# GpSimd waits for the first norm before its fills of ones, and the orders of all engines are drawn anew

### What is the reference?

```python
x = x + attention(layernorm(x), ctx, Wq, bq, Wk, bk, Wv, bv, Wo, bo)    # 16 heads, exact softmax
h = layernorm(x)
w = top2(softmax(h @ G))                     # 8 experts, the weights of the others are 0
out = sum_e w[e] * (silu(h @ gate[e].T) * (h @ up[e].T)) @ down[e].T    # 32 hidden units each
out = out + sum_e w[e] * (h @ loraA[e].T) @ loraB[e].T                  # rank 16
x = x + out
```

### What does the change do?

GpSimd now waits for n1:0, the normalised rows of the first batch, before it fills vaug with ones; the low weights and the rest come behind that fill. The constant matrix mean is set in the stage ident instead of ones, and the two stages that use it wait for ident. The lists of all five engines are new, with other banks; the sets of stages are the same.

```diff
--- before.py
+++ after.py
@@ -48,43 +48,43 @@
 
 ORDERS = {
     "tensor": """
-        k:0@0 xT:0@1 mean@2 q:0@1 v:0@3 k:1@0 xT:1@1 v:1@2 bias@3 max:0.0@4 max:0.1@6 max:0.2@0 q:1@3 v:2@2
-        max:0.3@4 max:0.4@0 max:0.5@6 xT:2@3 k:2@2 max:0.6@4 max:0.7@0 q:2@3 max:1.0@6 max:1.1@0 xT:3@2 mrow:0@4
-        k:3@5 max:1.2@6 max:1.3@2 q:3@4 max:1.4@0 attn:0.0@6 max:1.5@2 attn:0.1@0 max:1.6@6 attn:0.2@4 max:1.7@2
-        max:2.0@0 attn:0.3@6 u:0.0@4 mrow:1@5 attn:0.4@2 max:2.1@6 attn:0.5@0 u:0.1@4 attn:0.6@2 max:2.2@6
-        attn:0.7@0 u:0.2@4 attn:1.0@2 max:2.3@6 attn:1.1@0 u:0.3@4 attn:1.2@2 max:2.4@6 attn:1.3@0 u:1.0@5
-        max:2.5@2 attn:1.4@6 max:2.6@0 o:0@4 attn:1.5@2 max:2.7@0 attn:1.6@6 u:1.1@5 max:3.0@2 max:3.1@0 mrow:2@4
-        mlow@6 v:3@5 max:3.2@0 x2T:0@4 attn:1.7@6 max:3.3@2 u:1.2@5 attn:2.0@0 max:3.4@6 u:1.3@5 max:3.5@2
-        attn:2.1@0 attn:2.2@6 low:0@4 max:3.6@2 attn:2.3@0 u:2.0@5 attn:2.4@6 max:3.7@2 attn:2.5@0 u:2.1@5
-        attn:2.6@6 attn:2.7@2 mrow:3@4 glu:0.0@0 glu:0.1@1 o:1@4 attn:3.0@2 attn:3.1@6 u:2.2@5 attn:3.2@0
-        attn:3.3@2 u:2.3@5 u:3.0@6 attn:3.4@2 attn:3.5@4 attn:3.6@0 u:3.1@6 attn:3.7@2 x2T:1@7 o:2@4 low:1@5
-        lT:0@2 x2T:2@3 u:3.2@4 u:3.3@4 hT:0@0 glu:1.1@1 low:2@2 glu:1.0@3 lT:1@2 o:3@0 glu:2.0@1 x2T:3@0
-        glu:2.1@3 lT:2@2 hT:1@4 low:3@0 glu:3.1@4 down:0@1 hT:2@3 glu:3.0@5 lT:3@4 down:1@0 hT:3@1 down:2@5
-        down:3.1@4 down:3.0@5
+        k:0@0 xT:0@1 v:0@2 q:0@1 k:1@0 mean@2 v:1@1 xT:1@0 bias@3 max:0.0@4 max:0.1@6 max:0.2@0 q:1@2 v:2@3
+        max:0.3@0 max:0.4@4 max:0.5@6 xT:2@2 k:2@3 max:0.6@0 max:0.7@4 q:2@2 max:1.0@0 max:1.1@6 xT:3@3 mrow:0@4
+        k:3@5 max:1.2@2 max:1.3@0 q:3@4 max:1.4@2 attn:0.0@6 max:1.5@0 attn:0.1@2 max:1.6@6 attn:0.2@4 max:1.7@0
+        attn:0.3@2 max:2.0@6 u:0.0@4 mrow:1@5 attn:0.4@0 max:2.1@2 attn:0.5@6 u:0.1@4 attn:0.6@0 max:2.2@2
+        attn:0.7@6 u:0.2@4 attn:1.0@0 max:2.3@2 attn:1.1@6 u:0.3@4 attn:1.2@0 max:2.4@2 attn:1.3@6 u:1.0@5
+        max:2.5@0 max:2.6@2 attn:1.4@6 o:0@4 attn:1.5@0 max:2.7@2 attn:1.6@6 u:1.1@5 max:3.0@0 max:3.1@2 mrow:2@4
+        mlow@6 v:3@5 max:3.2@2 x2T:0@4 attn:1.7@0 max:3.3@6 u:1.2@5 attn:2.0@2 max:3.4@0 u:1.3@5 max:3.5@6
+        attn:2.1@2 attn:2.2@0 low:0@4 max:3.6@2 attn:2.3@6 u:2.0@5 attn:2.4@0 max:3.7@2 attn:2.5@6 u:2.1@5
+        attn:2.6@0 attn:2.7@2 mrow:3@4 glu:0.1@6 glu:0.0@4 o:1@7 attn:3.0@0 attn:3.1@2 u:2.2@5 attn:3.2@6
+        attn:3.3@0 u:2.3@5 u:3.0@2 attn:3.4@6 attn:3.5@4 attn:3.6@0 u:3.1@2 attn:3.7@6 x2T:1@3 lT:0@0 o:2@1
+        hT:0@2 low:1@3 u:3.2@0 u:3.3@0 x2T:2@1 glu:1.0@2 glu:1.1@3 low:2@0 lT:1@1 o:3@4 glu:2.0@5 x2T:3@4 hT:1@0
+        glu:2.1@1 low:3@4 glu:3.1@5 lT:2@4 glu:3.0@0 hT:2@1 down:0@2 down:1@3 hT:3@2 lT:3@0 down:2@1 down:3.1@0
+        down:3.0@1
     """,
     "scalar": """
-        c:0 wq bo qfill:1 wkh kfill:1 xTE:0 khi:0 wvh chi:2 qhi:0 n1:1 vE:0 wfh khi:1 xTE:1 kw:1 bp vE:1
-        n1:2 qhi:1 qw:1 vE:2 xTE:2 chi:3 n1:3 khi:2 kw:2 qhi:2 qw:2 mrE:0 xTE:3 khi:3 kw:3 qhi:3 e:0.0 qw:3
-        e:0.1-3 mrE:1 e:0.4-7 e:1.0-6 mrE:2 vE:3 x2hi:0 e:1.7 x2w:0 e:2.0-2 lowE:0 e:2.3-7 mrE:3 th:0.0 ex:0
-        th:0.1 e:3.0-1 e:3.3 e:3.2 e:3.4-5 x2hi:1 x2w:1 e:3.7 e:3.6 lowE:1 x2hi:2 x2w:2 lTE:0 ex:1 hTE:0 th:1.1
-        lowE:2 ex:2 th:1.0 th:2.0 lTE:1 x2w:3 th:2.1 hTE:1 lowE:3 ex:3 th:3.1 lTE:2 hTE:2 th:3.0 hTE:3 lTE:3
+        c:0 wq bo qfill:1 kfill:1 wvh khi:0 xTE:0 vE:0 n1:1 qhi:0 khi:1 kw:1 chi:2 wkh vE:1 xTE:1 chi:3 bp n1:3
+        n1:2 qhi:1 qw:1 vE:2 wfh xTE:2 khi:2 kw:2 qhi:2 qw:2 xTE:3 mrE:0 khi:3 kw:3 qhi:3 e:0.0 qw:3 e:0.1-3
+        mrE:1 e:0.4-7 e:1.0-6 mrE:2 vE:3 x2hi:0 e:1.7 x2w:0 e:2.0-2 lowE:0 e:2.3-6 mrE:3 e:2.7 th:0.1 ex:0 th:0.0
+        e:3.0-4 e:3.6 x2hi:1 e:3.5 x2w:1 lTE:0 e:3.7 lowE:1 hTE:0 ex:1 x2hi:2 x2w:2 th:1.0-1 lowE:2 lTE:1 th:2.0
+        ex:2 x2w:3 th:2.1 hTE:1 lowE:3 th:3.1 ex:3 th:3.0 hTE:2 lTE:2 hTE:3 lTE:3
     """,
     "vector": """
-        warm edge kfill:2 st1:0 kfill:0 n1:0 ws:0 st1:1 st1:2 klo:0 wsl:0 wfc qlo:0 bw:0 st1:3 mx:0.0 mx:0.2
-        mx:0.1 mx:0.3-5 mx:0.7 mx:0.6 mx:1.0-7 mx:2.0-1 uT:0.0 rd:0.0 mx:2.2 un:0.0 mx:2.3 uT:0.1 rd:0.1 mx:2.4
-        un:0.1 mx:2.5-6 x2:0 mx:2.7 uT:1.0 mx:3.1 wlc mx:3.0 mx:3.2-4 rd:1.0 mx:3.5 uT:1.1 mx:3.6 r1:0 rd:1.1
-        mx:3.7 st2:0 un:1.0 r2:0 un:1.1 uT:2.0 r3:0 rd:2.0 h:0.0-1 un:2.0 x2:1 st2:1 uT:2.1 rd:2.1 un:2.1 uT:3.0
-        rd:3.0 un:3.0 x2:2 st2:2 r1:1 r2:1 uT:3.1 rd:3.1 r3:1 un:3.1 h:1.1 r1:2 r2:2 h:1.0 r3:2 x2:3 st2:3 h:2.1
-        h:2.0 r2:3 r1:3 r3:3 wl:3 res:0 h:3.1 h:3.0 wh:3 res:1 res:2 res:3.1 res:3.0
+        warm edge kfill:2 st1:0 kfill:0 n1:0 st1:1 st1:3 klo:0 st1:2 ws:0 qlo:0 bw:0 wfc mx:0.0-7 wsl:0 mx:1.0-7
+        mx:2.0-1 uT:0.0 rd:0.0 mx:2.2 un:0.0 mx:2.3 uT:0.1 rd:0.1 mx:2.4 un:0.1 mx:2.5-6 x2:0 mx:2.7 uT:1.0
+        mx:3.1 mx:3.0 wlc mx:3.2-4 rd:1.0 mx:3.5 uT:1.1 mx:3.6 r1:0 rd:1.1 mx:3.7 st2:0 un:1.0-1 r2:0 uT:2.0
+        h:0.1 rd:2.0 r3:0 x2:1 st2:1 h:0.0 uT:2.1 rd:2.1 un:2.0-1 uT:3.0 rd:3.0 un:3.0 x2:2 st2:2 r1:1 r2:1 r3:1
+        uT:3.1 rd:3.1 un:3.1 h:1.0-1 r1:2 x2:3 r2:2 st2:3 h:2.0 r3:2 h:2.1 r2:3 r1:3 h:3.1 r3:3 wl:3 h:3.0 res:0
+        wh:3 res:1 res:2 res:3.1 res:3.0
     """,
     "gpsimd": """
-        qfill:0 qfill:2 earlier ident rs1:0 ones wkl rs1:1 wvl rs1:2 clo:2 klo:1 rs1:3 xo:1 qlo:1 xo:0 xo:3
-        clo:3 klo:2 xo:2 qlo:2 klo:3 wfl qlo:3 um:0.0 um:0.1 x2lo:0 um:1.0 um:1.1 rs2:0 um:2.0 wl:0 wh:0 rs2:1
-        um:2.1 um:3.0 x2lo:1 rs2:2 x2lo:2 um:3.1 wl:1 wh:1 wl:2 rs2:3 wh:2
+        earlier ident qfill:2 qfill:0 rs1:0 ones rs1:1 rs1:3 wvl rs1:2 klo:1 clo:2 wkl xo:0 qlo:1 clo:3 xo:1 xo:2
+        qlo:2 klo:2 xo:3 klo:3 qlo:3 wfl um:0.0 um:0.1 um:1.0 x2lo:0 um:1.1 rs2:0 wl:0 um:2.0 rs2:1 um:2.1 wh:0
+        um:3.0 x2lo:1 wl:1 um:3.1 rs2:2 x2lo:2 wh:1 rs2:3 wl:2 wh:2
     """,
     "sync": """
-        x:0 wk wf x:1 wv x:2 c:1 c:2 c:3 x:3 wo ks0:0 ks1:0 qs0:0 qs1:0 ks1:1 wd qs0:1 ks0:1 qs1:1 qs0:2 ms:0
-        ks1:2 qs1:2 ks0:2 ms:1 qs1:3 ks1:3 qs0:3 ks0:3 ms:2 ms:3 out:0 out:1 out:3.1 out:2 out:3.0
+        x:0 wk x:1 wv x:3 wf x:2 c:2 c:1 wo ks0:0 ks1:0 c:3 qs0:0 qs1:0 ks0:1 wd ks1:1 qs0:1 qs1:1 ks0:2 ms:0
+        qs1:2 ks1:2 qs0:2 ms:1 qs1:3 ks1:3 ks0:3 qs0:3 ms:2 ms:3 out:0 out:1 out:2 out:3.1 out:3.0
     """,
 }
 
@@ -372,6 +372,7 @@
             for name, b, i, _ in plan("gpsimd"):
                 if name == "ident":
                     pool.memset(mhalf[:], -0.5)
+                    pool.memset(mean[:], 1.0 / D)
                     link(pool.memset(ident[:], 0.0))
                     pool.affine_select(out=ident[:], in_=ident[:], compare_op=ALU.not_equal, fill=1.0, base=0,
                                        pattern=[[-1, P]], channel_multiplier=1).then_inc(done["ident"], 1)
@@ -381,7 +382,8 @@
                 if name == "qfill":
                     pool.memset(qstack[b][:].bitcast(F32), 0.0).then_inc(done["qfill"], 1)
                 if name == "ones":
-                    pool.memset(mean[:], 1.0 / D)
+
+                    wait(pool, "n1", 0)
                     for n in range(NVALUE):
                         ins = pool.memset(vaug[:, n, :, :, HD:QUAD], 1.0)
                     ins.then_inc(done["ones"], 1)
@@ -795,11 +797,11 @@
                     wait(pe, "bw")
                     pe.matmul(dst[:, 0], warm[:], bo_terms, start=True, stop=True).then_inc(done["bias"], 1)
                 if name == "mean":
-                    wait(pe, "ones")
+                    wait(pe, "ident")
                     wait(pe, "ws")
                     pe.matmul(dst.rearrange("p o f -> p (o f)"), mean[:], wf_sum, start=True, stop=True).then_inc(done["mean"], 1)
                 if name == "mlow":
-                    wait(pe, "ones")
+                    wait(pe, "ident")
                     wait(pe, "wsl")
                     pe.matmul(dst[:, 0, 0:LOW], mean[:], low_sum, start=True, stop=True).then_inc(done["mlow"], 1)
                 if name == "max":
```

### Where does the old version spend its time?

The page is one execution under the profiler, slowest core; times in us unless marked ns, Lnnn a source line. Parts: engine busy times, 40 slices in busy tenths (PEclk is TensorE's granted clock), DMA queues, the critical chain, the costliest instruction groups (busy, mean ns, idle before and its releaser), DMA issues.

```text
span 112.4 us, 2284 instructions
## 1 busy us (share of the span) xinstructions
PE 106.1 (94%) x876; PEld 81.1 (72%) x876; DVE 90.5 (81%) x181; ACT 72.9 (65%) x130; POOL 50.6 (45%) x83
## 2 busy tenths in 40 slices
PE   6995999999996999999999999999999999999990
PEld 6973888898885556576867668666868867758880
DVE  5599996979989988999989898955789976685231
ACT  1983898669867989966386897588983345241300
POOL 7893983977999602100015131852585352400000
PEclk9999999999999999999999999999999999999999
DMA  2999982377076102920000000000000000002205
GB/s 59 380 372 349 341 323 99 132 272 298 0 285 242 50 5 78 385 104 0 6 6 0 0 0 12 0 0 0 0 6 0 0 0 0 0 0 99 93 0 187
DMA packets 8468, 11.75 MB, mean 105 GB/s; under 512 B 713, under 2 KB 5002, under 8 KB 8458
## 3 DMA queue, kind: packets, MB, share of 16 engines
q1 hardware_dynamic: 7912, 11.09, 27.6%
q10 hardware_dynamic: 546, 0.53, 1.4%
HBM read 4.21 MB, written 1.05 MB: 47 GB/s over the span
## 4 chain that ended last, share of the span: by engine, by line
PE 79%; DVE 12%; ACT 3%; DMA 3%; issue 1%
PE unit L742 26%; PE unit L842 14%; PE unit L832 9%; PE unit L816 8%; PE unit L851 5%; PE unit L899 3%; PE unit L898 3%; PE unit L897 3%; DMA xs<-x 3%; DVE xn L620 2%; PE unit L858 2%; PE unit L786 2%; ACT probs L525 2%; DVE kstack L606 2%; PE unit L884 1%; PE unit L822 1%
## 5 line engine op out<-in xcount | busy, mean ns | idle before, releaser
L664 DVE TENSOR_REDUCE rowmax<-unit 128x4 f32<-128x1024 f32 x32 | 37.6, 1218 | 3.7 <-PE unit L816 3.6
L525 ACT ACTIVATE probs<-unit 128x1024 f32<-128x1024 f32 x32 | 31.4, 1027 | 5.7 <-PE unit L832 5.4
L842 PE MATMUL unit<-probs,vaug 128*32 128x256 f32 x256 | 16.7, 384 | 0.0
L832 PE MATMUL unit<-qstack,kstack 64*128 64x256 f32 x128 | 13.8, 308 | 1.0 <-DVE rowmax L664 0.8
L832 PEld LDWEIGHTS unit<-qstack,kstack 64*128 64x128 f32 x128 | 9.2, 185 | 6.4 <-issue 2.7
L816 PE MATMUL unit<-kstack,qstack 63*128 63x256 f32 x128 | 12.8, 299 | 0.1
L430 POOL TENSOR_TENSOR un<-uT,rden 128x256 f32<-128x256 f32 x8 | 5.0, 621 | 16.8 <-DVE rden L674 16.7
L816 PEld LDWEIGHTS unit<-kstack,qstack 63*128 63x128 f32 x128 | 9.1, 185 | 3.2 <-ACT probs L525 1.1
L842 PEld LDWEIGHTS unit<-probs,vaug 128*32 128x32 f32 x256 | 6.9, 109 | 5.0 <-issue 0.2
L742 PE MATMUL unit<-wf,x2T 128*128 128x136 f32 (+1 forms) x40 | 8.1, 345 | 0.0
L742 PE MATMUL unit<-xT,wq 128*128 128x256 f32 x32 | 7.9, 389 | 0.0
(11 more groups left out here) (145 smaller groups left out, 223.5 us busy)
## 6 DMA issues: line engine op xcount, KB each, us to landing
kstack<-k_hi SPq DMA_DIRECT2D x8, 256.0 KB, 2.5
qstack<-q_hi SPq DMA_DIRECT2D x8, 256.0 KB, 2.5
xs<-x SPq DMA_DIRECT2D x4, 256.0 KB, 6.2
kstack<-k_lo SPq DMA_DIRECT2D x4, 256.0 KB, 2.5
qstack<-q_lo SPq DMA_DIRECT2D x4, 256.0 KB, 2.3
cT<-ctxT SPq DMA_DIRECT2D x3, 256.0 KB, 6.9
out<-xs SPq DMA_DIRECT2D x3, 256.0 KB, 2.2
wf<-wffn SPq DMA_DIRECT2D x1, 648.0 KB, 5.8
```

The costliest lines, as they stand in the source:

```text
L525: act.activation(probs[:, n % NPAIR], unit[BANK["attn", b, i] // 2][:], ACT.Exp, scale=SCALE)\
L664: dve.tensor_reduce(rowmax[:, b % 2, :, :, i].rearrange("p t j -> p j t"), unit[BANK["max", b, i] // 2][:], AX.X, ALU.max).then_inc(done[" ...
L832: ins = pe.matmul(pair[:, j, t], kstack[b][rows, i, t * P:(t + 1) * P], qstack[b][rows, i], start=True, stop=True)
L842: ins = pe.matmul(dst[QUAD * j:QUAD * (j + 1), i % 2], vaug[:, b % NVALUE, t, 4 * i + j], probs[:, n % NPAIR, j % 2, t], start=(t == 0), s ...
```

### What were the times without the change?

| what | value |
|---|---|
| time, median of 3 runs (lowest, highest) | 114.2 us (114.12, 114.23) |
| the profiled execution | 114.14 us, its span 112.4 us |
| TensorE matmul busy | 106.1 us, 94% |
| VectorE busy | 90.5 us, 81% |
| ScalarE busy | 72.9 us, 65% |
| GpSimd busy | 50.6 us, 45% |
| chain that ended last | PE 79%, DVE 12%, ACT 3%, DMA 3%, issue 1% |
| moved by DMA in the first slices of 2.81 us | 59, 380, 372, 349, 341 GB/s |

### What did the forecast say?

TensorE was taken to bound the kernel, so the head's gain of about 1.2 us counts in full at the end; with 0.1 us off for small holes, 114.2 - 1.1 = 113.1 us, range 112.6 to 114.1.

### Faster or slower?

Run time went down by 1.3%.

The kernel after took 112.7 us (median of 4, 112.54 to 112.98) where the one before took 114.2: ratio 0.9874, 95% interval 0.9861 to 0.9887, or 1.5 us less. The profiled execution took 112.84 us with a span of 111.0 us.

The account below looks back on a forecast made before the run.

Parts of the forecast that it names:

- 1.2 us less in the head: Head: transposes of the first batch start at about 8.4 instead of 9.61 us, a gain of about 1.2 us.
- 0.1 us back: Whole kernel: 0.1 us taken off the gain for small holes, leaving 114.2 - 1.1 = 113.1 us.
- TensorE bounds the kernel: Whole kernel: TensorE is busy almost without a break from 9.61 us, so the first norm's gain counts fully at the end.
- the norm, 0.96 us at most without GpSimd: Head, VectorE: two passes of 0.48 us each with GpSimd idle, so the norm begun at 7.10 ends near 8.1 us.
- the fixed 8.40 us of one trace: Head, TensorE: k:0's last matmul ends at 6.51 + 1.89 = 8.40 us, and the transposes can begin no sooner.
- 9.61 - 8.40: Head: old start of the transposes minus the end of k:0, about 1.2 us gained of 1.4 that VectorE saves.
- keeping GpSimd quiet beside the norm: Head: the norm took 2.37 us while GpSimd filled vaug and computed wk_lo; the change keeps GpSimd quiet just then.
- the tail keeps its work and adds nothing: Tail: the same last matmuls, with more work between the last glu and hT:3; no gain counted there.
- the later load of c:1 would not matter: First stage: c:1 moves from seventh to ninth on its queue, in near 11 us; k:1 wants it near 12.5.
- new holes for 115.0 us: Middle and tail: two row-max passes too late would cost about 2 us, for 115.0 us; chance of slower 0.10.

Follow-up runs that it names:

- the additional fills and no wait: The kernel after without the wait for n1:0 and with three more 128x512 fills into probs ahead of the fill of vaug: 113.20 us (113.07 to 114.26).

### Why was the prediction right, and where its parts were off?

The forecast was 113.1 us, range 112.6 to 114.1, by 1.2 us less in the head and 0.1 us back; 112.7 us were measured, 1.5 us less. **The main cause is the norm of the first batch.** Its two passes on VectorE took 2.37 us beside GpSimd's fills and wk_lo, and 0.55 us in the kernel after; TensorE's wait for them, 1.21 us, vanished, and it reached the first scores at 17.96 instead of 19.02 us. With the wait for the norm put into the old kernel alone, it took 112.93 us against 114.15: 1.2 of the 1.5 us. The rest, about 0.3 us, is the new order of the tail.

**That TensorE bounds the kernel, so that its idle time in the head is worth its full length at the end: right.** The lead of 1.06 us at the first scores was still 0.99 us near 90 us; TensorE was busy 20.00 of 20 us in the middle both times.

**That the norm, 0.96 us at most without GpSimd, would no longer hold TensorE, and k:0 would: right in the kernel after.** The norm ended at 8.00 us there, the transposes began at 8.74, behind k:0. The limit was taken as the fixed 8.40 us of one trace, though. When k:0 ends varies from execution to execution: with unchanged work ahead of it, it began anywhere from 5.81 to 6.82 us. So 9.61 - 8.40 was sharper than one trace allows. By medians the head gave 1.2 us, as forecast: 1.22 with the wait alone in the old kernel, 1.23 with the new head on the old tail. In the profiled execution, whose k:0 began late, it gave 1.06, and where k:0 began early the surplus went into other waits. That the number fits to 0.1 us is partly luck.

**That the change works by keeping GpSimd quiet beside the norm: right, but the wait is only one of two ways in it.** With the new orders and no wait the kernel took 112.83 us, as good as the kernel after. GpSimd's long instruction on the low weights no longer followed the fills there; the norm took 1.32 us and still ended before k:0. In the old kernel, that instruction moved by one place was enough for 0.9 us (113.23 against 114.15); keeping it away as well as the fills gave 1.2. The prediction named the fills and the low weights side by side, and did not say that moving the second alone is nearly enough.

**That the tail keeps its work and adds nothing, with 0.1 us off for small holes: this is the step that failed.** The tail gave about 0.3 us by the medians instead of taking 0.1: 0.5 up to the last matmuls, of which 0.1 to 0.3 was lost again behind them. Before, TensorE waited for the residual sum after the attention of the last batch, x2:3, which stood in VectorE's list behind the routing weights of batch 2 (r3:2) and a stage of batch 1; from the last glu matmuls to the transposes behind that wait 0.87 us passed, and 0.46 after. The trace of before showed this wait, 0.3 us, in its list of waits; the prediction did not ask whether the new lists keep it. The new tail, put behind the old head with the wait, brought 112.93 down to 112.67 us, and the old tail behind the new head took 112.96 against 112.7. Moving only x2:3 ahead did not do it: that took 113.46 us, because VectorE then stood idle for x2:3 with r3:2 behind it, and TensorE waited 0.9 us for the low-rank part. Another 0.1 us ahead of the last matmuls, and what is lost behind them, were not traced to a place.

**That the later load of c:1 would not matter: right for the profiled execution, narrowly.** The load was to be in near 11 us; it took 7.5 us from its issue at 4.87 and was in near 12.3, and k:1 began at 12.63 without a wait. With the same head and the old tail, in an execution whose k:0 began at 5.82 us, k:1 waited 0.3 us for it. With 11 warming matmuls instead of 13 it waited 0.3 us too, and with c:1 moved ahead of c:2 as well, the median fell from 112.69 to 112.5 us, with ranges that overlap.

**That the redrawn orders could open new holes for 115.0 us: did not happen.** TensorE's waits in the profile after were all there before.

### What carries over to other kernels?

When an engine's pass takes several times as long as the same shape elsewhere in the trace, look at what GpSimd runs beside it, and try moving the longest instruction: one wait or one place in a list was worth about 1 us of 114 here. Such a gain is real only up to the next limit, so list the waits that lie within a few tenths behind it, and do not add up two edits that remove the same overlap. Read each wait of the bounding engine in the trace of before and ask of each whether the new order keeps it: the 0.3 us for xs were there to be seen.

### What did the runs show of the hardware that was not expected?

**A held pass ends shortly behind an instruction of GpSimd.** VectorE's passes over 128x256 in SBUF ended 0.15 us after GpSimd's instruction each time: 8.21 after a fill that ended at 8.06 and 9.47 after wk_lo's 9.32 in the kernel before, 8.33 after 8.18 with the orders alone. The sum low_sum, which reads two SBUF inputs of 128x136, took 1.34 us beside GpSimd's wv_lo in the kernel before, to 0.15 us behind its end, and 0.29 with GpSimd idle in the kernel after. The distance is not the same for all: a sum of 1x256 with two SBUF inputs, 0.41 us by itself, ended 0.27 us behind cT_lo in the run with wk_lo moved, and the 128x2 and 128x16 products below 0.02 to 0.03. A pass on a PSUM input was not held: q_lo took 0.86 us beside cT_lo, and 0.88 in the kernel after. Nor was the two-input sum wf_sum (128x512) beside the fills of vaug in the run of the wait alone, 0.69 us against 0.68 and 0.66 elsewhere. The trace of before, VectorE and then GpSimd:

```profile
7.10 1.11 DVE L620 TENSOR_SCALAR xn<-xs,mv,rstd 128x256 f32<-128x256 f32 x1
8.13 1.34 DVE L620 TENSOR_SCALAR xn<-xs,mv,rstd 128x256 f32<-128x256 f32 x1
12.61 1.34 DVE L647 TENSOR_TENSOR low<-wf 128x136 f32<-128x136 f32 x1
15.07 0.86 DVE L631 SCALAR_TENSOR_TENSOR q_lo<-unit,wq,q_hi 128x256 fp32r<-128x256 f32 x2
...
7.54 0.52 POOL L386 MEMSET vaug<- 128x512 f32 x1
12.53 1.27 POOL L397 TENSOR_TENSOR wv_lo<-wv,wv_hi 128x512 fp32r<-128x512 f32 x1
15.30 1.28 POOL L408 TENSOR_TENSOR cT_lo<-cT,cT_hi 128x512 fp32r<-128x512 f32 x1
```

This is what the Trainium skill says in SBUF — State Buffer, section "SBUF: two separate sides": the port pair that VectorE and GpSimd share is an exclusive lock, taken by VectorE's instructions in a 2-port mode or, only against a GpSimd instruction that reads SBUF, by those with two SBUF inputs. The cases above agree with it, though which mode an instruction ran in can't be seen in a trace. They add that back-to-back fills can keep a pass waiting through two of them (7.10 to 8.21 us before), and through only one in another run (8.25 to 8.94 us with the additional fills and no wait).

**The wait in the tail shows the same hold.** In the kernel before, two small products of r3:2, right ahead of x2:3 in VectorE's list, run beside GpSimd's weighing of hid, two instructions from 89.07 to 90.26 us. They took 0.52 and 0.56 us there, and 0.16 and 0.18 in the kernel after, where GpSimd is nearly idle beside them. The trace of before, then of after:

```profile
89.18 0.52 DVE L711 TENSOR_TENSOR einv<-einv,rstd 128x2 f32<-128x2 f32 x1
89.73 0.56 DVE L715 TENSOR_TENSOR weight_low<-ex,einv 128x16 f32<-128x16 f32 x1
90.41 0.68 DVE L683 TENSOR_TENSOR xs<-unit,xs 128x512 f32<-128x512 f32 x1
```

```profile
92.33 0.16 DVE L713 TENSOR_TENSOR einv<-einv,rstd 128x2 f32<-128x2 f32 x1
92.53 0.18 DVE L717 TENSOR_TENSOR weight_low<-ex,einv 128x16 f32<-128x16 f32 x1
```

That is 0.7 us ahead of a sum for which TensorE waited 0.25 us, so the hold alone may account for that wait. No run kept GpSimd away from these two products, so this is a reading of the traces and not shown.

**The warming matmuls do not turn fast at a fixed time.** The weight loads of a warming matmul took 333 ns at first and 192 later in the kernel before, but never under 288 in the kernel after, and k:0 began at 6.51 and 6.82 us. The granted clock of these stretches reads 1.00 in both, the higher level of 2.4 GHz; what sets the moment was not tried.

**The granted clock fell after a stretch with holes, in some executions.** In the profiled execution with the additional fills and no wait (114.46 us, where most of that kernel's took about 113.2), the windows from 34 us on:

```profile
34.00:36.00 2.00, 1.16 (x18) 0.85 (x14) 1.92 (x2) 2.00 (x6) 0.98 (x1) 1.00 0.84 320
36.00:38.00 2.00, 1.79 (x17) 1.28 (x16) 2.00 (x3) 2.00 (x4) 1.73 (x2) 0.91 0.06 16
38.00:40.00 2.00, 2.00 (x20) 0.70 (x18) 1.83 (x2) 0.87 (x1) 1.88 (x1) 0.50 0.00 0
```

TensorE was busy 1.16 of 2 us, and then ran at 0.50 of full speed, the level of 1.2 GHz, for some 3 us (the next window, 40 to 42 us, reads 0.73). The kernel before has the same wait for rowmax in front of it (1.24 of 2 us busy) and kept 1.00 in its profile, and so did the old kernel with the wait alone (1.08 of 2). Why some executions drop and others do not stays open.
